# Second attention pass: scores in six PSUM banks by pairs of heads, exponentials pair by pair

## What was changed

`head_banks` becomes one tensor of six banks (the same physical banks that were named 2 to 7). The four heads of a unit are two pairs, and the pairs take the three pairs of banks in turn. The exponential of a unit becomes two instructions, one for each pair, each with its own count on `exp_done`. The scores of unit n wait for the first pair of unit n - 1 only. `turn_max(1)` writes bank 7, which now also holds scores, so its result is copied out (`keep_max(1)`) ahead of the first exponential, and not after the second; the scores of unit 1 and later wait for that copy.

```diff
-        head_banks = ctx.enter_context(nc.psum_tensor("head_banks", [P, 4, 512], F32))
-        banks_hi = [ctx.enter_context(nc.psum_tensor(f"bank{i}", [P, 512], F32)) for i in range(6, 8)]
-        banks = [t[:] for t in banks_lo] + [head_banks[:, h, :] for h in range(4)] + [t[:] for t in banks_hi]
+        head_banks = ctx.enter_context(nc.psum_tensor("head_banks", [P, 6, 512], F32))
+        banks = [t[:] for t in banks_lo] + [head_banks[:, h, :] for h in range(6)]
...
+        def pair_bank(n, pair):
+
+            return 2 * ((2 * n + pair) % 3)
...
-                act.activation(probsT[:, n % 2].rearrange("p h a q -> p h (a q)"), head_banks[:], ACT.Exp,
-                               scale=HD ** -0.5).then_inc(exp_done, 1)
-
+                for pair in range(2):
+                    bank = pair_bank(n, pair)
+                    act.activation(probsT[:, n % 2, 2 * pair:2 * pair + 2].rearrange("p h a q -> p h (a q)"),
+                                   head_banks[:, bank:bank + 2], ACT.Exp, scale=HD ** -0.5).then_inc(exp_done, 1)
+
+            keep_max(1)
             for n in range(B * NWIN * DC):
                 exponents(n)
-                if n == 1:
-                    keep_max(1)
...
                 if n == 0:
                     pe.wait_ge(max_taken, B * NWIN * DC)
                 else:
-                    pe.wait_ge(exp_done, n)
-                pe.wait_ge(maxT_ready, b + 1)
+                    pe.wait_ge(exp_done, 2 * n - 1)
+                pe.wait_ge(maxT_ready, 1 if n == 0 else B)
+                bank = [pair_bank(n, h // 2) + h % 2 for h in range(4)]
...
-                        pe.matmul(head_banks[:, h, a * WIN:(a + 1) * WIN], kT[hd, g, row0 + a * P:row0 + (a + 1) * P],
+                        pe.matmul(head_banks[:, bank[h], a * WIN:(a + 1) * WIN], kT[hd, g, row0 + a * P:row0 + (a + 1) * P],
...
-                        last = pe.matmul(head_banks[:, h, a * WIN:(a + 1) * WIN], slot_ones[hd, NWIN * g + w, :],
+                        last = pe.matmul(head_banks[:, bank[h], a * WIN:(a + 1) * WIN], slot_ones[hd, NWIN * g + w, :],
...
-                pe.wait_ge(exp_done, n + 1)
+                pe.wait_ge(exp_done, 2 * n + 2)
```

More of the change, by code:

```diff
@@ L1244, in maxima @@
                 dve.wait_ge(scores_ready, n + 1)
-                dve.tensor_reduce(neg_max[:, n % 2], head_banks[:].rearrange("p h (q k) -> p h q k", q=2),
+                dve.tensor_reduce(neg_max[:, n % 2], head_banks[:, 0:4].rearrange("p h (q k) -> p h q k", q=2),
                                   AX.X, ALU.max, negate=True).then_inc(max_taken, 1)
```

## What the kernel has to compute

```python
# B, L, C, H, W = 2, 512, 512, 16 heads, window 256; D = 32; STRIDE = 128
qw, kw, vw = q[:, :, idx, :], k[:, :, idx, :], v[:, :, idx, :]     # overlapping windows of 256 rows
scores = jnp.einsum('bhnqd,bhnkd->bhnqk', qw, kw) / jnp.sqrt(jnp.float32(D))
probs = jax.nn.softmax(scores, axis=-1)
ow = jnp.einsum('bhnqk,bhnkd->bhnqd', probs, vw)
o = ow.transpose(0, 2, 3, 1, 4).reshape(b, nw * W, c) @ w_out + b_out
return o[:, :l, :]          # the two first windows of each batch row are enough
```

## Baseline

| | |
|---|---|
| median of 3 runs | 528.0 us (527.19 to 529.5) |
| profiled execution, its own time / its span | 526.19 us / 524.1 us |
| busy over the span: PE / PEld / DVE / ACT | 458.1 / 360.0 / 324.1 / 203.4 us |
| second pass with surroundings, 152.00 to 206.50 us: PE / DVE / ACT busy | 50.48 / 35.47 / 30.31 of 54.50 us |
| one unit of it, 165.00 to 168.35 us: PE / DVE / ACT busy | 3.24 / 2.48 / 1.88 of 3.35 us |
| granted TensorE clock in 152.00 to 206.50 us | 1.00 |

### Profiler output for the unedited kernel

One profiled execution on the slowest core, in us unless ns is written; L12 is line 12 of the kernel. 1 busy time (PEld: TensorE's weight loads), 2 busy tenths in 40 slices (PEclk: granted clock), 3 DMA queues, 4 the chain that ended last, 5 costly groups with the idle time before them and its releaser, 6 DMA issues.

```text
span 524.1 us, 10085 instructions
## 1 busy us (share of the span) xinstructions
PE 458.1 (87%) x3130; PEld 360.0 (69%) x3131; DVE 324.1 (62%) x462; ACT 203.4 (39%) x242; POOL 169.6 (32%) x213
## 2 busy tenths in 40 slices
PE   3489989999989999986159999999999999999971
PEld 3376648778755555876047888878888888887860
DVE  5736995874756777767856666666336666375320
ACT  3738873101115554432034444444115553342210
POOL 4999692000001222232030353323223545222111
PEclk9789999999999999997559999999999999999996
DMA  8970003000000000385156888797847697588421
GB/s 288 404 278 2 0 9 152 1 1 0 2 1 3 3 1 3 116 292 179 75 162 209 277 252 293 236 309 232 248 100 217 235 300 244 173 216 273 146 46 13
DMA packets 32715, 78.51 MB, mean 150 GB/s; under 512 B 5152, under 2 KB 5152, under 8 KB 32672
## 3 DMA queue, kind: packets, MB, share of 16 engines
q1 hardware_dynamic: 27392, 68.19, 37.5%
q0 software_dynamic: 4336, 9.44, 9.0%
q10 hardware_dynamic: 944, 0.33, 0.2%
HBM read 69.29 MB, written 9.44 MB: 150 GB/s over the span
## 4 chain that ended last, share of the span: by engine, by line
PE 57%; DVE 14%; ACT 10%; POOL 6%; issue 5%; DMA 5%; SPq 2%; DVEq 0%; ACTq 0%; POOLq 0%
PE bank L1810 15%; PE head_banks L1828 15%; ACT probsT L930 6%; DVE neg_max L1245 4%; DVE w_lo L1270 4%; PE head_banks L1659 3%; PE head_banks L1685 3%; PE bank L1645 3%; POOL oh_hi L577 3%; DMA w_raw<-in_L_ffn_W_dram 3%; PE bank L1634 2%; PE head_banks L1840 2%; ACT w_hi L941 2%; PE bank L1541 2%; PE bank L1757 2%
## 5 line engine op out<-in xcount | busy, mean ns | idle before, releaser
L1270 DVE TENSOR_TENSOR w_lo<-w_raw,w_hi 128x2048 f32 (+1 forms) x32 | 72.7, 2291 | 20.7 <-ACT w_hi L941 20.6
L941 ACT ACTIVATE w_hi<-w_raw 128x2048 f32 (+1 forms) x32 | 60.5, 1911 | 11.8 <-DMA w_raw<-in_L_ffn_W_dram 7.6
L1810 PE MATMUL bank<-w_hi,xT_hi 128*128 (+1 forms) x152 | 61.8, 407 | 2.5 <-DVE xT_lo L1413 1.4
L1828 PE MATMUL head_banks<-w_hi,hT_hi 128*128 x152 | 61.0, 401 | 3.1 <-DVE hT_lo L1427 3.1
L1810 PE MATMUL bank<-w_lo,xT_hi 128*128 (+1 forms) x152 | 59.8, 393 | 0.0
L1828 PE MATMUL head_banks<-w_hi,hT_lo 128*128 x152 | 59.4, 391 | 0.0
L1828 PE MATMUL head_banks<-w_lo,hT_hi 128*128 x152 | 59.3, 390 | 0.0
L612 POOL TENSOR_TENSOR oT_lo<-o_f,oT_hi 128x256 fp32r<-128x256 f32 x16 | 11.7, 730 | 119.1 <-DVE oT_hi L1282 119.1
L1245 DVE TENSOR_REDUCE neg_max<-head_banks 128x8 f32<-128x2048 f32 x16 | 36.7, 2292 | 19.4 <-PE head_banks L1659 19.4
L1810 PE MATMUL bank<-w_hi,xT_lo 128*128 (+1 forms) x152 | 47.4, 393 | 0.0
L1427 DVE SCALAR_TENSOR_TENSOR hT_lo<-head_banks,hT_hi 128x512 fp32r<-128x512 f32 x38 | 24.5, 687 | 33.4 <-ACT hT_hi L963 33.4
(11 more groups left out here) (264 smaller groups left out, 964.5 us busy)
## 6 DMA issues: line engine op xcount, KB each, us to landing
w_raw<-in_L_ffn_W_dram SPq DMA_DIRECT2D x34, 1024.0 KB, 5.8
b_row<-in_L_ffn_b_dram SPq DMA_DIRECT2D x20, 512.0 KB, 5.1
b_row<-in_L_ffn_b_dram SPq DMA_DIRECT2D x20, 256.0 KB, 4.7
ctx_sb<-in_ctx_dram SPq DMA_DIRECT2D x2, 2048.0 KB, 14.7
wq_raw<-in_L_attn_w_qkv_dram SPq DMA_DIRECT2D x4, 768.0 KB, 16.8
out_dram<-x_res SPq DMA_DIRECT2D x8, 256.0 KB, 5.0
x_rows<-x SPq DMA_DIRECT2D x8, 256.0 KB, 2.9
x_res<-in_x_dram SPq DMA_DIRECT2D x7, 256.0 KB, 8.0
```

The lines of the kernel that those rows point to most:

```text
L941: act.activation(w_hi[:, bass.ds(base + q * QCOLS, QCOLS)], w_raw[:, q % 2, :], ACT.Copy).then_inc(hi_split, 1)
L1270: dve.tensor_tensor(w_lo[:, bass.ds(base + q * QCOLS, QCOLS)], w_raw[:, q % 2, :], w_hi[:, bass.ds(base + q * QCOLS, QCOLS)].bitcast(F32), ...
L1810: last = pe.matmul(banks[a], x_part[:, k, :], w[:, bass.ds(s + k * H + a * 512, 512)], start=(k == 0 and x_part is xT_hi and w is w_hi), s ...
L1828: last = pe.matmul(banks[4], h_part[:, k, :], w[:, bass.ds(s + DC * H + k * D, D)], start=(k == 0 and h_part is hT_hi and w is w_hi), stop ...
```

## On the chip

New time over old: 0.9953, so close to no change.

The changed kernel takes 525.0 us (median of 20 runs, 522.84 to 528.51) beside 527.59 us for the kernel before (20 runs, 524.42 to 530.04): ratio 0.9953, 95% interval [0.9936, 0.997], so about 2.6 us less where 3.5 us less was forecast. Beside the later runs the same kernel came to 523.94 us against 527.45 us, ratio 0.9938 [0.9913, 0.9963]. The prediction gave 0.72 to a gain of over 0.5%: the first set falls just short of it with 0.47%, the later one shows 0.62%, and both intervals contain 0.5%.

A forecast was written before the change was run, and what follows sets the result against it. With the wait for the exponential gone, TensorE alone sets the second attention pass's pace; fourteen to fifteen units gain 3.6 to 3.9 us, less about 0.17 us at the last weighing, net 3.5 us: 524.5 us, range 522.5 to 527.2.

The forecast's parts named there:

- That the wait was short because the weighing covered most of it: Second attention pass: weighing takes 1.78 us of the 1.88 us exponential; TensorE could start next scores at 169.27, starts at 169.53.
- The size of the term: Second attention pass: a unit falls to 3.09 us, 0.26 us less; fourteen to fifteen units gain 3.6 to 3.9 us.
- the two small terms below: Pass's ends: early maxima copy about 0.7 us, offset by a 0.86 us shorter first exponential; last weighing about 0.17 us longer.
- The price of the split: Exponential in two instructions: a pair takes about 1.02 us; the last weighing waits for both, about 0.17 us longer than one.
- The early copy of the maxima: Before the first exponential: costs about 0.7 us, but that exponential is 0.86 us shorter, so second unit's scores start as before.
- That the shift reaches the end: From the pass's end, directly ahead of the output projection: nearly all of the net 3.5 us reaches the kernel's end.
- The rival way: Second pass: doubled exponentials queue neighbouring units worse, expert weights' transfers come microseconds later; about 531 us; chance of slower 0.03.

## Looking back

### Why the direction was right and the gain smaller than forecast

The main cause of the measured gain is that TensorE no longer waits for the exponential in the second attention pass. A unit of the pass went from 3.35 to 3.17 us, and the pass became 2.67 us shorter (53.65 to 50.98 us from its first scores to its last weighing); the kernel went from 527.59 to 525.0 us. Two runs show that it is this and nothing else in the change. With everything of the change kept but the scores waiting for both pairs of heads, a unit took 3.41 us and the kernel 531.35 us against 528.12 us; in its profile about 1.4 us of that stand in one unit at a lower clock (4.79 us instead of 3.41). With nothing of the change, but half of the exponential left out from the third unit on, a unit took 3.17 us and the kernel 524.85 us against 528.12 us. The six banks in turn are the means by which the scores may start early; by themselves they bring nothing.

**That the wait was short because the weighing covered most of it** was right. The idle weight loads showed 0.59 us a unit, and the forecast counted only 0.26 us of that. The true figure is 0.18 us.

**The size of the term was the step that failed.** The forecast took TensorE's own work in a unit as 1.31 us of scores and twice the first half of the weighing, 2 x 0.89 us, so 3.09 us. The second half takes 0.97 us up to the next scores. Over 14 units the 0.08 us make 1.1 us, which more than covers the distance between the forecast 3.5 us and the measured 2.67 us of the pass; the two small terms below, each better than forecast, make up the rest. The second half is longer because TensorE turns there from matmuls of 128 rows and 32 columns to others of 32 rows and 128 columns: weight loads, which between the halves start 0.22 us ahead of the matmuls (163.76 against 163.98 us), stop for 0.41 us. Two further waits, already fulfilled, set between the halves left the unit at 3.17 us; one small matmul with the scores' 32 rows there, into the same bank, made the first half 1.00 us and the unit 3.51 us. The trace of the kernel before had the number: at its last weighing, where nothing is waited for, the second half takes 0.97 us until the output projection, which again has another shape. Its rows:

```profile
207.31 1.05 PE L1704 MATMUL bank<-probsT,ones_sum 128*32 128x256 f32 x16
208.28 0.50 PE L1757 MATMUL head_banks<-w_out_hi,oT_hi 128*128 128x512 f32 x1
```

**The price of the split** was forecast at 0.17 us once, at the last weighing, and 1.02 us for a pair. A pair took 1.022 us, and the last weighing starts 3.42 us after the last scores instead of 3.35 us, 0.07 us later. The one exponential of 1.877 us became 1.94 us in two, which the weighing covers in every unit but the last.

**The early copy of the maxima** was forecast to be covered by the shorter first exponential. That held with 0.21 us to spare: from the first to the second scores 3.14 us (152.30 to 155.44) instead of 3.35 (152.77 to 156.12). Together: 0.21 us at the first unit, 14 x 0.181 = 2.53 us, less 0.07 us at the last, make the 2.67 us (3.354 us a unit before, by 14 units from 156.12 to 203.07 us; 3.173 us after, by 14 units from 155.44 to 199.86 us).

**That the shift reaches the end** fits the medians, but not the first pair of profiles. The pass gave 2.67 us; the medians fell by 2.6 us beside one set of runs of the kernel before and by 3.5 us beside another. In the one pair of profiles compared first, the lead of 3.14 us at the last weighing shrank to 0.7 us at the end: 1.59 us were given back in the output projection, where the granted clock was 0.73 after the change and 1.00 before, and about 1 us at the first experts, where ScalarE waited 2.43 us instead of 1.62 us for the expert weights. A second profile of the same changed kernel had a span of 521.7 us instead of 523.4, so one pair of profiles does not tell what reaches the end. With six matmuls put into TensorE's idle time in the output projection, twelve matmuls behind it took 2.87 us instead of 4.45 in the profile, but the medians were 523.99 us with and 523.94 us without them, so nothing shows that the median hangs on it. Why executions of one kernel lie more than 5 us apart (522.84 to 528.51 us) was not found. It goes in part with the clock: the two executions with the highest mean granted clock (0.956) took 522.84 and 523.23 us, the two with the lowest (0.943) 528.51 and 525.24 us.

The rival way, 531 us through a worse order of units and later weight transfers, did not come about; the longer wait for weights at the first experts, about 1 us in one profile, is all that the runs show of it. That time was reached only by the kernel that took the early release back, and there by the wait itself, and by a lower clock behind one long idle stretch.

### What to carry to other kernels

When a wait is to be removed, its worth is the time from when the waiting engine could start to when it does start, and not the idle time shown beside its weight loads: here 0.18 us of 0.59 us. Take the engine's own pace from a place where that same turn happens without a wait, not from the neighbouring half that is followed by more of the same shape. Where TensorE alternates between matmuls that use the array in different shapes, the number of turns is part of the cost: here the turn out of the weighing took about 0.1 us each time, and the turn back was not measured by itself.

### What the runs showed of the hardware beyond that

- A fulfilled wait between matmuls of the same shape cost TensorE nothing that can be seen: 0.89 us for the half ahead of two such waits and 0.89 us without them.
- After TensorE had stood still for 2.30 us (154.51 to 156.81 us) at the start of the pass, the granted clock was 0.64 over the next 4.79 us; after 1.39 us of idle time at the same place in the changed kernel, and 1.60 us in the kernel before, it stayed at 1.00.
- Behind the same 1.45 us of idle time in the output projection the clock stayed at 1.00 in the kernel before and fell to 0.73 in the profile of the changed kernel, so the length of that wait alone does not tell the outcome.
